# A transformer block on eight cores: the bias of the values moved behind the softmax, the first evictions of values moved to ScalarE, the first loads reordered

## The diff under test

The bias of the values is no longer added when they are evicted. It becomes a column for each head and is added to the head's normalised result by ScalarE (`biased`), which also takes over the write to `OST` or `OT`; VectorE's product is now written back to `OF`. What waited for VectorE's product waits for this addition. The values of the first two heads are evicted by ScalarE (`first_value_out`), those of later heads still by VectorE, as a plain copy. The broadcast of the bias row leaves the first loads, and tiles 4 and 5 of x are issued ahead of the key weights and of the query weights.

```diff
                 x_tile(2)
                 x_tile(3)
+                x_tile(4)
                 key_weights(0)
-                e.dma_start(out=brow[:, :], in_=brows[0:1, :].partition_broadcast(128)).then_inc(s_brow, 16)
+                x_tile(5)
                 query_weights(0)
-                for n in range(4, TAU):
+                for n in range(6, TAU):
                     x_tile(n)
...
                 for h in range(SPILL):
-                    e.wait_ge(s_on, 2 * (h + 1))
+                    e.wait_ge(s_ob, 2 * (h + 1))
                     e.dma_start(out=ot_d[h], in_=OST[h % 2][:, :]).then_inc(s_ost[h % 2], 16)
...
-                e.wait_ge(s_on, 2 * NH)
+                e.wait_ge(s_ob, 2 * NH)
                 for dc in range(4):
                     project_out(0, dc, FIRST[dc], NH - 1, NH)
...
+                def first_value_out(j):
+                    e.wait_ge(s_vmm, j + 1)
+                    e.activation(V[:, j * 512:(j + 1) * 512], bank(4 + j % 2), AF.Copy).then_inc(s_vev, 1)
+
+                def biased(k, hh):
+
+                    e.wait_ge(s_on, 2 * k + hh + 1)
+                    if k < SPILL:
+                        if k >= 2:
+                            e.wait_ge(s_ost[k % 2], 16 * (k // 2))
+                        dst = OST[k % 2][:, hh * 512:(hh + 1) * 512]
+                    else:
+
+                        e.wait_ge(s_kmm, 8 * NH)
+                        dst = OT[:, k * SP + hh * 512:k * SP + (hh + 1) * 512]
+                    e.activation(dst, OF[:, hh * 512:(hh + 1) * 512], AF.Identity,
+                                 bias=bcol[:, 2 * NJ + k:2 * NJ + k + 1]).then_inc(s_ob, 1)
...
+                        if m % 2 == 1 and m >= 3:
+                            first_value_out((m - 3) // 2)
                         if m % 4 == 0 and m > 0:
                             key_out(0, m // 4 - 1, 6)
                             if m // 4 <= 2:
                                 query_out(0, m // 4 - 1, 7)
+                first_value_out(15)
                 key_out(0, NCH - 1, 6)
...
+                        if h > 0 and t in (7, 13):
+                            biased(h - 1, t // 13)
                     e.wait_ge(s_pv, TAU * (h + 1))
                     if h > 0:
-                        e.wait_ge(s_on, 2 * h)
+                        e.wait_ge(s_ob, 2 * h)
                     for hh in range(2):
                         e.activation(OF[:, hh * 512:(hh + 1) * 512], bank(4 + hh), AF.Copy).then_inc(s_of, 1)
+
+                biased(NH - 1, 0)
+                biased(NH - 1, 1)
...
-                def value_out(p, j, b):
+                def value_out(p, j):
                     e.wait_ge(s_vmm, 16 * p + j + 1)
-                    e.tensor_tensor(V[:, j * 512:(j + 1) * 512].rearrange("p (t n) -> p t n", n=256),
-                                    bank(b).rearrange("p (t n) -> p t n", n=256),
-                                    brow3[:, :, p * 256:(p + 1) * 256].broadcast_to([128, 2, 256]),
-                                    ALU.add).then_inc(s_vev, 1)
+                    e.tensor_copy(V[:, j * 512:(j + 1) * 512], bank(7)).then_inc(s_vev, 1)
...
-                    if n % 2 == 0 and n >= 4:
-                        if n == 4:
-                            e.wait_ge(s_brow, 16)
-                        value_out(0, n // 2 - 2, 4 + (n // 2 - 2) % 2)
                     if n > 0:
                         m = n - 1
...
                                 e.wait_ge(s_of, 2 * k + hh + 1)
...
-                                e.tensor_tensor(dst, OF[:, hh * 512:(hh + 1) * 512], RC[:, :], ALU.mult).then_inc(s_on, 1)
+                                half = OF[:, hh * 512:(hh + 1) * 512]
+                                e.tensor_tensor(half, half, RC[:, :], ALU.mult).then_inc(s_on, 1)
```

More of the change, by code:

```diff
@@ L114, in build_program @@
     w2 = nc.dram_tensor("w2", [4 * NGH // 4, 128, 4 * 512], F32, kind="ExternalInput").ap()
-    bcols = nc.dram_tensor("bcols", [128, 2 * NJ], F32, kind="ExternalInput").ap()
-    brows = nc.dram_tensor("brows", [2, D], F32, kind="ExternalInput").ap()
+    bcols = nc.dram_tensor("bcols", [128, 3 * NJ], F32, kind="ExternalInput").ap()
+    brows = nc.dram_tensor("brows", [1, D], F32, kind="ExternalInput").ap()
     consts = nc.dram_tensor("consts", [128, 384], BF16, kind="ExternalInput").ap()
@@ L131, in build_program @@
     ones = at("ones", 128, BF16, R + 512)
-    bcol = at("bcol", 2 * NJ, F32, R + 768)
-    cst = at("cst", 8, F32, R + 896)
-    st = at("st", 12 * 32, F32, R + 928)
+    bcol = at("bcol", 3 * NJ, F32, R + 768)
+    cst = at("cst", 8, F32, R + 960)
+    st = at("st", 12 * 32, F32, R + 992)
     nc.const_aps.register(F32, 0.0, cst[:, 0:1])
@@ L213, in build_program @@
         s_on = sem("s_on")
+        s_ob = sem("s_ob")
         s_ost = [sem(f"s_ost{i}") for i in range(2)]
@@ L290, in _ @@
                 e.wait_ge(s_vev, 8 * 16)
-                e.dma_start(out=brow[:, :], in_=brows[1:2, :].partition_broadcast(128)).then_inc(s_brow, 16)
+                e.dma_start(out=brow[:, :], in_=brows[0:1, :].partition_broadcast(128)).then_inc(s_brow, 16)
                 for g in range(NGH):
@@ L521, in _ @@
                 e.wait_ge(s_ot, 16 * SPILL)
-                e.wait_ge(s_on, 2 * (NH - 1))
+                e.wait_ge(s_ob, 2 * (NH - 1))
                 for dc in range(4):
@@ L779, in shift_of @@
                                     ALU.mult, ALU.mult).then_inc(s_nm, 1)
-                brow3 = brow[:, :].unsqueeze(1)
-                def value_out(p, j, b):
+                def value_out(p, j):
                     e.wait_ge(s_vmm, 16 * p + j + 1)
-                    e.tensor_tensor(V[:, j * 512:(j + 1) * 512].rearrange("p (t n) -> p t n", n=256),
-                                    bank(b).rearrange("p (t n) -> p t n", n=256),
-                                    brow3[:, :, p * 256:(p + 1) * 256].broadcast_to([128, 2, 256]),
-                                    ALU.add).then_inc(s_vev, 1)
+                    e.tensor_copy(V[:, j * 512:(j + 1) * 512], bank(7)).then_inc(s_vev, 1)
                 e.memset(cst[:, 0:1], 0.0).then_inc(s_set, 1)
@@ L809, in _ @@
                                         ALU.subtract, ALU.mult).then_inc(s_xn, 1)
-                value_out(0, 15, 5)
                 for h in range(NH + 1):
@@ L825, in _ @@
                         if h < NH - 1 and h % 2 == 1 and t % 2 == 1:
-                            value_out((h + 1) // 2, t // 2, 7)
+                            value_out((h + 1) // 2, t // 2)
                         if h > 0 and t in (1, 2, 3, 4, 7, 8, 9, 10):
@@ L860, in _ @@
                 FIRST = (0, 1, 2, 6)
-                e.wait_ge(s_brow, 32)
+                e.wait_ge(s_brow, 16)
                 def rows_out(i):
@@ L987 @@
         "bcols": np.ascontiguousarray(np.concatenate(
-            [f32(L0_attn_bq).reshape(NJ, 128).T, f32(L0_attn_bk).reshape(NJ, 128).T], axis=1)),
-        "brows": np.ascontiguousarray(np.stack([f32(L0_attn_bv), f32(L0_attn_bo)])),
+            [f32(L0_attn_bq).reshape(NJ, 128).T, f32(L0_attn_bk).reshape(NJ, 128).T, f32(L0_attn_bv).reshape(NJ, 128).T], axis=1)),
+        "brows": f32(L0_attn_bo).reshape(1, D),
         "consts": np.concatenate([np.eye(128, dtype=np.float32), h128, np.ones((128, 128), np.float32)],
```

## What the kernel has to compute

```python
def attention(h):
    q = h @ wq.T + bq
    k = h @ wk.T + bk
    v = h @ wv.T + bv
    p = softmax(q_heads @ k_heads.T / sqrt(128))       # 16 heads
    return (p @ v_heads).merge_heads() @ wo.T + bo

def ffn(h):
    return fwht(silu(h @ W1.T) * (h @ W3.T)) @ W2.T     # fwht over 8192 columns

x = x + layernorm(attention(layernorm(x)))
x = x + layernorm(ffn(layernorm(x)))
```

## Where the time went without the edit

| | us |
|---|---|
| median of 3 runs | 3517.89 |
| the runs | 3225.43, 3517.89, 3825.45 |
| the profiled execution | 3244.7 |
| span of its slowest core (core 4) | 3242.8 |
| spans of its eight cores | 3215.5 to 3242.8 |
| PE busy (matmuls of TensorE) in that span | 3011.0 (93%) |
| DVE busy (VectorE) | 1453.4 (45%) |
| ACT busy (ScalarE) | 981.9 (30%) |
| first stage: start of the first scores | 197.78 |
| PE, DVE, ACT busy from 120 to 160 us | 35.73, 31.83, 17.96 |
| DMA from 30 to 40 us | 165 GB/s, the 16 DMA engines full |
| PE, DVE, ACT busy from 600 to 1,600 us | 980.54, 598.75, 479.81 |

### Profiler output for the unedited kernel

The page is one execution under the profiler, slowest core; times in us unless marked ns, Lnnn a source line. Parts: engine busy times, 40 slices in busy tenths (PEclk is TensorE's granted clock), DMA queues, the critical chain, the costliest instruction groups (busy, mean ns, idle before and its releaser), DMA issues.

```text
span 3242.8 us, 45553 instructions; the slowest of 8 cores (3215.5 to 3242.8 us)
## 1 busy us (share of the span) xinstructions
PE 3011.0 (93%) x15888; PEld 1578.1 (49%) x16192; DVE 1453.4 (45%) x1846; ACT 981.9 (30%) x1729; POOL 119.3 (4%) x222
## 2 busy tenths in 40 slices
PE   5899999999999999999865899999999998999993
PEld 3645656465655656465332344444444443444441
DVE  5845464656556464656754222321531323700003
ACT  3444353535445353635522211111111111000002
POOL 1100000000000000001000000000000000000000
PEclk9879999999999999999988999999999999999996
DMA  8730110201010110203822244444444443444462
GB/s 132 106 46 17 20 24 4 37 11 30 17 30 17 18 26 5 36 12 54 172 78 63 79 81 73 70 78 76 70 77 78 69 75 69 76 78 78 74 160 104
DMA packets 40824, 196.00 MB, mean 60 GB/s; under 512 B 5024, under 2 KB 5024, under 8 KB 27296
## 3 DMA queue, kind: packets, MB, share of 16 engines
q0 software_dynamic: 31392, 152.06, 29.0%
q1 hardware_dynamic: 9216, 41.01, 3.8%
HBM read 324.65 MB, written 20.45 MB: 106 GB/s over the span
## 4 chain that ended last, share of the span: by engine, by line
PE 90%; DVE 3%; DMA 2%; issue 2%; ACT 1%; SPq 1%; POOL 0%; DVEq 0%; ACTq 0%; POOLq 0%
PE ps L575 27%; PE ps L367 14%; PE ps L352 14%; PE ps L599 14%; PE ps L479 6%; PE ps L424 6%; PE ps L504 4%; PE ps L359 3%; DMA OT<-ot_d 1%; PE ps L375 1%; DMA xin<-x_all 1%; DVE st L762 1%; PE ps L555 1%; SPq L322 1%; ACT YB L742 0%
## 5 line engine op out<-in xcount | busy, mean ns | idle before, releaser
L575 PE MATMUL ps<-yT,W 128*128 128x512 bf16 x4013 | 900.8, 379 | 5.4 <-ACT yT L696 0.9
L823 DVE TENSOR_TENSOR ACC<-ACC,PT 128x1024 f32<-128x1024 f32 x480 | 586.0, 1221 | 412.1 <-ACT PT L653 404.2
L653 ACT ACTIVATE PT<-ps 128x512 bf16<-128x512 f32 x1024 | 553.7, 596 | 670.5 <-PE ps L424 467.0
L575 PEld LDWEIGHTS ps<-yT,W 128*128 128x128 bf16 x4096 | 400.9, 98 | 484.6 <-issue 2.8
L352 PE MATMUL ps<-xnT,WK 128*128 128x512 bf16 x2010 | 504.2, 384 | 2.6
L367 PE MATMUL ps<-WV,xnT 128*128 128x256 bf16 x4096 | 504.6, 278 | 1.1 <-DVE V L785 0.4
L367 PEld LDWEIGHTS ps<-WV,xnT 128*128 128x128 bf16 x4096 | 406.8, 100 | 102.5 <-issue 4.4
L599 PE MATMUL ps<-W,hid 128*128 128x512 bf16 x2007 | 442.8, 381 | 11.7 <-DVE hid L906 9.5
L913 DVE TENSOR_TENSOR HP<-SIL,ps 128x512 bf16<-128x512 bf16 x128 | 88.0, 688 | 641.9 <-PE ps L575 604.7
L599 PEld LDWEIGHTS ps<-W,hid 128*128 128x128 bf16 x2048 | 200.9, 98 | 253.4 <-issue 14.9
L352 PEld LDWEIGHTS ps<-xnT,WK 128*128 128x128 bf16 x2048 | 202.1, 99 | 244.3 <-issue 24.1
(11 more groups left out here) (60 smaller groups left out, 1162.5 us busy)
## 6 DMA issues: line engine op xcount, KB each, us to landing
W<-w POOLq DMA_DIRECT2D x64, 1024.0 KB, 9.9
W<-w POOLq DMA_DIRECT2D x64, 512.0 KB, 5.1
xin<-x_all POOLq DMA_DIRECT2D x32, 512.0 KB, 7.1
WV<-wv POOLq DMA_DIRECT2D x8, 1024.0 KB, 11.7
WK<-wk POOLq DMA_DIRECT2D x16, 512.0 KB, 6.8
WQ<-wq POOLq DMA_DIRECT2D x16, 512.0 KB, 6.1
WO<-wo POOLq DMA_DIRECT2D x16, 512.0 KB, 22.7
XR<-x_all SPq DMA_DIRECT2D x8, 1024.0 KB, 8.1
```

Of the source, the lines that this page charges most:

```text
L575: last = e.matmul(bank(2 * w + n % 2), W13[g % 4][:, (w * NJ + kj) * 128:(w * NJ + kj + 1) * 128], yT[:, kj * SP + hh * 512:kj * SP + (hh ...
L653: e.activation(PT[n % 3][:, hh * 512:(hh + 1) * 512], bank((2 * n + hh) % 3), AF.Exp, bias=EXP_SHIFT, scale=EXP_SCALE).then_inc(s_exp, 1)
L823: e.tensor_tensor(ACC[:, :], PT[(n - 1) % 3][:, :] if t == 0 else ACC[:, :], PT[n % 3][:, :], ALU.add).then_inc(s_acc, 1)
```

## Expected

Some 3,000 us of TensorE work stays untouched; VectorE's loop with TensorE and a transfer wait hold the first stage. -7 - 23 + 5 = -25 us from about 3,225 gives 3,200 us, range 3,165 to 3,240.

## On the chip

Faster: a run takes 0.61% less time than it did.

The change made the kernel 0.6% faster: the ratio of the times is 0.9939, with a 95% interval of 0.9916 to 0.9962, and the medians of five runs are 3206.12 us after and 3225.43 us before. Runs in which a die ran at a lower clock, up to some 600 us longer, are left out of the ratios, here and in the experiments. The profiled execution took 3204.5 us, with the cores' spans from 3197.7 to 3202.7 us.

A forecast was written before the change was run, and what follows sets the result against it.

The forecast's parts named there:

- The first loads: Start of first stage: fifth tile of x no longer queues behind key weights, bias rows and query weights; 7 us saved.
- The evictions: First stage: moving value evictions to ScalarE cuts VectorE's waiting loop; 3.3 us for each of seven groups, 23 us saved.
- Attention: ScalarE gains 32 operations of about 0.6 us and waits for VectorE's product in its queue; 4 us lost.
- the feared stall of 2 us: Attention, opposing case: each of 32 additions stalls exponentials by 0.6 plus 1.4 us; 64 us lost, ending at 3,270 us.
- Behind the last head: After attention's last head: the extra step costs 0.7 us.

## Review

### Why the prediction was right, with one term twice too large

The forecast was 3,200 us, 25 us faster, in three terms: 7 us from the first loads, 23 us from taking the first evictions of values off VectorE, and 5 us lost in attention and behind the last head. The time fell by 19 us, to 3206 us, and the direction and the place were right: the first scores start 20.6 us earlier (medians of the cores), and all that comes behind is the same within 1.4 us in each part. That the total came within 6 us of the forecast is partly luck: the gain of the evictions was put too high by 11 us, and that of the loads too low by 2 and the cost in attention too high by 4, which took back half of it.

**The main cause is the pace of the first stage, which VectorE and the first transfers set.** Two parts of the change share the gain. With the evictions alone put back on VectorE, ahead of the normalisation, the first scores came 9.9 us later than in the changed kernel; with the old loads and the broadcast put back as well, another 7.6 us later. These two make up 17.5 of the 20.6 us. The other 3.1 us lie between that last kernel, in which only the attention part was changed, and the kernel before, and do not show in the time: over the executions in which every core had a mean clock of 0.97 or more, the median span of the eight cores was 3216.7 to 3219.9 us before and 3217.9 to 3220.2 us in that kernel. It was 3210.1 and 3210.8 us with the evictions alone put back, and 3200.8 to 3201.9 us in the changed kernel. So the gain of some 17 us by this measure is made up by the two: some 9 us by the evictions and some 8 us by the loads and the broadcast.

**The first loads: 7 us forecast, 9.0 us measured at the first keys.** The mechanism held. The fifth tile of x no longer stands behind three transfers of 0.5 MB; VectorE began its statistics at 30.14 us without waiting for a transfer, where it had begun at 38.99 us after 7.63 us of waiting. That agrees with the Trainium skill, "DMA: Bandwidth & Descriptors", section "Two DMAs through the same engine are not ordered", by which the descriptors within one queue of an engine start in order. The prediction held back 2 us because the weights are still needed, and that was not needed: the query weights, last of the early loads, landed 32.0 us after their issue at 5.84 us, ahead of the first keys at 41.97 us on that core:

```profile
WQ<-wq POOLq DMA_DIRECT2D x1, 512.0 KB, 32.0
```

With the old order but without the broadcast the first keys and the first scores both started 4.0 us later than in the changed kernel (medians of the six cores whose clock was not lowered), so the order has a share of its own.

**The evictions: 23 us forecast, 11.6 us measured from the first keys to the first scores. This is the step that was mis-sized.** The prediction took 20.33 us for four tiles, from the core whose profile was shown, and expected to save 3.3 us in each of seven groups. But that core and one other had a lower clock (0.964 over the whole span, the other six 0.973 to 0.975) and took 20.2 us, and the six took 18.0 us; it is for these two cores that the profiled execution took 3244.7 us, where the other six had ended by 3222.0 us. Their pace after the change is 16.7 us, so 1.3 us are saved per four tiles, and more only in the last group (17.5 to 13.2 us on core 2). Rows of the windows view show the difference (core 4 before, then core 2 before; us, then the busy time of PE, PEld, DVE, ACT and POOL, the granted clock, DMA share and GB/s):

```profile
120.00:160.00 40.00, 35.73 (x284) 26.47 (x284) 31.83 (x68) 17.96 (x42) 4.01 (x8) 0.76 0.71 107
...
120.00:160.00 40.00, 33.60 (x311) 26.00 (x311) 35.78 (x77) 20.01 (x46) 4.95 (x10) 0.91 0.74 124
```

After the change core 2 has in the same stretch:

```profile
120.00:160.00 40.00, 35.11 (x365) 28.42 (x363) 31.85 (x68) 26.38 (x60) 3.95 (x7) 1.00 0.59 94
```

The core that was read had a clock of 0.76 there, one of the majority 0.91, and after the change it is 1.00. On core 2 VectorE was busy for 35.78 of 40 us, on core 4 for 31.83: with TensorE slower, VectorE waited longer for it (23.0 us for the matmuls of values in the first stage on core 4, 13.6 us on core 2), and the rows that were read overstated the waiting that the other cores had to give back. On a core with such a clock the saving would have been near the forecast, as far as one group shows: with ScalarE evicting and the old order of loads, core 0 had a granted clock of 0.81 from 139 us on, and its normalisations four tiles apart stood at 136.25 and 152.98 us, 16.7 us apart, where core 4 had 20.3 us before.

**What the evictions cost was more than half waiting, and the rest work.** The prediction named the loop: VectorE waits for the matmuls of values, evicts, and only then normalises the tile that TensorE needs next. On core 2 VectorE waited 13.6 us in all for these matmuls in the first stage; after the change it waits for none. Moving the same evictions on VectorE behind the normalisation gave back 5.8 of the 9.9 us, and the chain then ran on VectorE without a break from 72.5 to 150 us. The remaining 4.1 us go with VectorE's added time (four tiles in 17.4 instead of 16.7 us), which only another engine can take. The clock that TensorE was granted is not the cause: with the evictions back on VectorE ahead of the normalisation, three groups of four tiles on one core took 17.9 to 18.0 us at a granted clock of 1.00 (85 to 139 us). The changed kernel still runs at VectorE's pace: a tile costs it 4.04 us, four of them 16.2 of the 16.7 us. That the eviction became a plain copy saved VectorE nothing: the addition from PSUM took 692 ns and the copy takes 692 ns. That agrees with the Trainium skill, "VectorE: DVE Perf Modes", section "Why PSUM operands drop a tier", by which any operand in PSUM caps VectorE at its 2x mode, and a float32 one at 1x.

**Attention: 4 us of cost forecast, none measured.** The 32 additions take ScalarE 0.722 us each, 23 us in all, and the stretch from the first scores to the output projection is 1398.9 us against 1399.9. With the attention part alone the time was 0.9997 of before (0.998 to 1.0014). Over that stretch the waits of the scores' matmuls for exponentials were 8.8 us in 17 waits on core 2 both before and after: ScalarE's slack swallowed the additions (its idle time before the exponentials fell from 662.3 to 644.1 us on that core), and the feared stall of 2 us for each did not occur.

**Behind the last head: 0.7 us forecast, 0.8 us seen** as TensorE's wait for the last head's result, 2.2 us against 1.4. The output projection as a whole grew by 1.4 us; the rest of that was not followed up.

### What to carry to other kernels

Before a pace is read from the profile of the slowest core, compare the granted clock and the same pace on the other cores: a row of a core with a lowered clock sizes a gain that the rest do not have. Where two engines feed each other in turn, an operation that waits for the other engine can cost more ahead of the one that releases it than behind (here 9.9 us against 4.1 us); moving it is worth trying even where the engine can't be changed. An engine that is half idle on the whole can still set the pace of a stage, so work is best moved off the engine that is busy in that stage, on to one whose added work shows up in no wait.

### What was not expected of the hardware

A wait on TensorE cost more than its length. On core 2 of the kernel before, TensorE had been idle for 9.02 us, and the 16 matmuls of values behind that took 3.24 us (at 45.92 us), a little later 1.75 us. The granted clock was 0.50, that is 1.2 GHz, from 38.6 to 48.8 us, and 1.00 from 50 to 60 us. In the changed kernel the longest idle time of that core from 30 to 60 us was 2.01 us, and the granted clock was 1.00 throughout. Rows of TensorE's timeline, before and after (the last column is the idle time):

```profile
44.05 1.87 PE L375 MATMUL ps<-ident,xin 128*128 128x128 bf16 x16 [9.02 <-DVE xin L808]
...
39.34 1.05 PE L377 MATMUL ps<-ident,xin 128*128 128x128 bf16 x16 [2.01 <-DVE xin L827]
```

The slow rows also appear behind a shorter wait. With VectorE evicting ahead of the normalisation, the 16 matmuls that took 3.28 us, at 115.86 us, came behind an idle time of 2.04 us:

```profile
114.75 1.11 PE L377 MATMUL ps<-ident,xin 128*128 128x128 bf16 x16 [2.04 <-DVE xin L822]
```

They too lie in a stretch with a granted clock of 0.50 (115.9 to 119.3 us); in the 3.9 us ahead of it TensorE had been busy for 1.86 us, at a clock of 1.00. Up to the first scores each core of the kernel before had several such stretches, and seven of the eight cores of the changed kernel had none. Why a wait of 2.04 us was followed by slow matmuls there, and one of 2.01 us in the changed kernel was not, these runs do not show.
